# Accumulating the wide second product in PSUM over all panels, and turning v on VectorE instead of TensorE

### Which function is being tuned?

```python
h = jnp.maximum(_layernorm(x, axis=-1), 0.0)          # x is 5120 x 64, float32
u = par_u[0] * par_u[1] * (diag_u[:, None] * h[:2048] @ W_u) + h[:2048]
i = par_i[0] * par_i[1] * (diag_i[:, None] * h[2048:] @ W_i) + h[2048:]
e = jnp.concatenate([u, i], axis=0)
v = adj.T @ e                                         # adj is 5120 x 5120, float32
z = adj @ v
x + (z - mean(z)) * rsqrt(var(z) + eps) * gamma + beta + h
```

### What does the change do?

Panel 0's v is still transposed by TensorE. For panels 1 to 9 VectorE turns v in blocks of 32 x 32 (`turn_v`), and ScalarE (12 copies) and GpSimd (4 copies) spread it. The wide sums stay in four PSUM banks over panels 0 to 8, and VectorE takes them out once (`take_wide`). The narrow sums of a panel go to the free halves of the v banks and to two spare banks. TensorE's order in a period is now: eight pairs of panel p, narrow part and wide part of p - 1 in a row, twelve pairs of p. v of a panel is summed in two halves of a bank; ScalarE keeps the first (`keep_v`) and VectorE adds the second.

```diff
     TAKE_AT = 16
-    LAST_STEP = 2 * (PANELS - 1)
...
             for p in range(1, PANELS):
                 for k in range(GROUPS):
                     if p >= 2:
-                        sp.wait_ge(step_done, 2 * (p - 2) + (1 if k < 2 * WIDE // LOAD else 2))
+                        sp.wait_ge(wide_done if k < 2 * WIDE // LOAD else narrow_done, p - 1)
                     load(p, k)
...
+            pool.wait_ge(gamma_ready, 1)
+            for p in range(1, PANELS):
+                pool.wait_ge(v_turned, p)
+                at_least(pool, wide_done, p - 1)
+                at_least(pool, narrow_done, p - 1)
+                for g in range(G // 2, G):
+                    for half_d in range(2):
+                        rows, blocks = v_part(p, 1, half_d, g)
+                        at_least(pool, v_pooled, G * (p - 1) + 2 * (g - G // 2) + half_d)
+                        nc.gpsimd.tensor_copy(rows, blocks).then_inc(v_pooled, 1)
...
+            def keep_v(p):
+                act.wait_ge(pair_added, PAIRS * p + WIDE_AT)
+                if p < PANELS - 1:
+                    act.wait_ge(narrow_done, p)
+                act.wait_ge(v_turned, p - 1)
+                nc.scalar.copy(v_first[:], v_sum[p % 2][:, 0:W // 2]).then_inc(v_kept, 1)
+            def repeat_v(p):
+                act.wait_ge(v_turned, p)
+                at_least(act, wide_done, p - 1)
+                at_least(act, narrow_done, p - 1)
+                for g in range(G // 2 if p == PANELS - 1 else G):
+                    for half_d in range(2):
+                        rows, blocks = v_part(p, 0, half_d, g)
+                        last = nc.scalar.copy(rows, blocks)
+                last.then_inc(v_ready, 1)
+                for g in range(G // 2):
+                    for half_d in range(2):
+                        rows, blocks = v_part(p, 1, half_d, g)
+                        last = nc.scalar.copy(rows, blocks)
+                last.then_inc(v_ready, 1)
...
+            take_first_v()
+            move_first_v()
+            for p in range(1, PANELS):
+                if p > 1:
+                    keep_v(p)
                 repeat_v(p)
...
+            def turn_v(p):
+                dve.wait_ge(pair_added, PAIRS * (p + 1))
+                at_least(dve, v_ready, 2 * (p - 1))
+                at_least(dve, v_pooled, G * (p - 1))
+                rows = v_t[:].rearrange("p j c -> p (j c)")
+                if p == 1:
+                    dve.wait_ge(v_flipped, 1)
+                    nc.vector.transpose(rows, v_sum[1][:, 0:W // 2]).then_inc(v_turned, 1)
+                else:
+                    dve.wait_ge(v_kept, p - 1)
+                    nc.vector.tensor_tensor(rows, v_sum[p % 2][:, W // 2:W], v_first[:], ALU.add).then_inc(v_added, 1)
+                    dve.wait_ge(v_added, p - 1)
+                    nc.vector.transpose(rows, rows).then_inc(v_turned, 1)
...
+            def take_wide():
+                dve.wait_ge(wide_done, PANELS - 1)
+                for g in range(G):
+                    nc.vector.tensor_copy(h_acc[:, 0:WIDE, g, :], h_sum[g][:].rearrange("p (t r) -> p t r", r=SQ)
+                                          ).then_inc(h_taken, 1)
+            def take_narrow(p):
+                dve.wait_ge(narrow_done, p + 1)
+                at_least(dve, v_kept, p)
+                at_least(dve, h_taken, G * p)
...
+            for p in range(1, PANELS - 1):
+                ahead = WIDE_AT if p > 1 else 0
+                turn(p, 0, ahead)
+                take_narrow(p - 1)
+                turn(p, ahead, TAKE_AT)
+                turn_v(p)
                 turn(p, TAKE_AT, PAIRS)
+            last_p = PANELS - 1
+            turn(last_p, 0, WIDE_AT)
+            take_wide()
+            turn(last_p, WIDE_AT, TAKE_AT)
+            turn_v(last_p)
+            dve.wait_ge(v_turned, PANELS - 1)
+            for g in range(G // 2, G):
+                for half_d in range(2):
+                    rows, blocks = v_part(last_p, 0, half_d, g)
+                    nc.vector.tensor_copy(rows, blocks).then_inc(v_shared, 1)
+            turn(last_p, TAKE_AT, PAIRS)
+            take_narrow(last_p - 1)
...
+            def add_pairs(p, first, end, split):
                 if first == 0:
-                    at_least(pe, v_taken, p - 1)
+                    at_least(pe, v_taken, 1 if p > 1 else 0)
+                    at_least(pe, v_turned, p - 2)
+                    at_least(pe, h_taken, 1 if p == 1 else G * (p - 1))
+                if first == split:
+                    pe.wait_ge(v_kept, p - 1)
+                    pe.wait_ge(h_taken, G * p)
                 for u in range(first, end):
                     if p == 0:
                         pe.wait_ge(first_in[u], 16)
-                    elif 2 * u % LOAD == 0:
+                    elif 2 * u % LOAD == 0 or u == first:
                         pe.wait_ge(adj_in[p % 2][2 * u // LOAD], 16 * (p // 2 + p % 2))
+                    part = v_sum[p % 2][:, 0:W // 2] if u < split else v_sum[p % 2][:, W // 2:W]
                     for t in range(2 * u, 2 * u + 2):
                         for h in range(2):
...
-            def flip_v(p):
-                pe.wait_ge(v_taken, p + 1)
...
-                    last = nc.tensor.transpose(v_flip[:, P * k:P * k + P], v_t[:, P * k:P * k + P], ident[:])
+                    last = nc.tensor.transpose(spare[0][:, P * k:P * k + P],
+                                               v_t[:].rearrange("p j c -> p (j c)")[:, P * k:P * k + P], ident[:])
                 last.then_inc(v_flipped, 1)
...
+            def wide_sums(p, g, j, first, end):
+                for h in range(2):
+                    last = nc.tensor.matmul(
+                        h_sum[g][D * h:D * h + D, 0:WIDE * SQ].rearrange("d (b t r) -> d b t r", b=2, r=SQ),
+                        block_of(p, g, j), wide_rows(p, h, g, j), start=p == 0 and first, stop=p == PANELS - 2 and end)
+                return last
...
+            def wide_step(p):
+                pe.wait_ge(pair_turned, PAIRS * p + WIDE)
+                pe.wait_ge(v_pooled, G * p)
+                pe.wait_ge(v_ready, 2 * p)
+                for j in range(BLOCKS):
+                    for g in range(G):
+                        last = wide_sums(p, g, j, False, j == BLOCKS - 1)
+                last.then_inc(wide_done, 1)
+            def narrow_step(p):
+                pe.wait_ge(pair_turned, PAIRS * p + PAIRS)
+                at_least(pe, v_pooled, G * p)
+                at_least(pe, v_ready, 2 * p)
+                for k in range(BLOCKS // 2):
+                    for g in range(G):
+                        for h in range(2):
+                            j = BLOCKS // 2 * h + k
+                            last = nc.tensor.matmul(
+                                rest_sums(p, g)[D * h:D * h + D].rearrange("d (t r) -> d t r", r=SQ),
+                                block_of(p, g, j), rows_of(p, 2 * WIDE, NARROW, g, j),
+                                start=k == 0, stop=k == BLOCKS // 2 - 1)
+                last.then_inc(narrow_done, 1)
...
+            last_p = PANELS - 1
+            flip_first_v()
+            first_wide_step()
+            narrow_step(0)
+            add_pairs(1, 0, PAIRS, PAIRS)
+            for p in range(2, PANELS):
+                add_pairs(p, 0, WIDE_AT, WIDE_AT)
+                if p < last_p:
+                    narrow_step(p - 1)
                 wide_step(p - 1)
-                add_pairs(p, ahead, PAIRS)
-                pe.wait_ge(h_taken, G * (2 * p - 1))
-                pe.wait_ge(pair_turned, PAIRS * p)
-                narrow_step(p - 1, h_sum, range(G)).then_inc(step_done, 1)
-                flip_v(p)
-            last_p = PANELS - 1
+                add_pairs(p, WIDE_AT, PAIRS, WIDE_AT)
+            pe.wait_ge(h_taken, SUMS - G)
+            narrow_step(last_p - 1)
...
+            pe.wait_ge(v_shared, G)
             pe.wait_ge(pair_turned, PAIRS * last_p + HALF)
-            half_step(last_p, 0, early, range(G)).then_inc(step_done, 1)
...
+            half_step(0, early, range(BLOCKS)).then_inc(last_done, 1)
+            pe.wait_ge(h_taken, SUMS)
             pe.wait_ge(pair_turned, PAIRS * last_p + WIDE)
```

More of the change, by code:

```diff
@@ L31, in build @@
     CHUNKS = T // CHUNK
-    JB = W // P
     NARROW = T - 2 * WIDE
@@ L36, in build @@
     assert 2 * D == P and TU * P == NU and TU % CHUNK == 0 and NARROW == CHUNK and 2 * WIDE % LOAD == 0
-    WIDE_AT = 4
+    WIDE_AT = 8
     TAKE_AT = 16
-    LAST_STEP = 2 * (PANELS - 1)
+    JB = W // P
+    BLOCKS = W // SQ
+    SUMS = G * PANELS
     with ExitStack() as ctx:
@@ L60, in build @@
         h_acc = sb("h_acc", [P, WIDE + NARROW, G, SQ])
-        v_rep = sb("v_rep", [P, G, JB, D])
-        v_t = sb("v_t", [P, W // 2])
+        v_rep = sb("v_rep", [P, 2, BLOCKS, D])
+        v_t = sb("v_t", [P, BLOCKS // 2, SQ])
+        v_first = sb("v_first", [P, W // 2])
         ident = sb("ident", [P, P])
@@ L81, in build @@
```

(164 more changed lines are left out.)

### Where does the old version spend its time?

The page is one execution under the profiler, slowest core; times in us unless marked ns, Lnnn a source line. Parts: engine busy times, 40 slices in busy tenths (PEclk is TensorE's granted clock), DMA queues, the critical chain, the costliest instruction groups (busy, mean ns, idle before and its releaser), DMA issues.

```text
span 389.7 us, 12437 instructions
## 1 busy us (share of the span) xinstructions
PE 373.7 (96%) x5826; PEld 221.8 (57%) x5826; DVE 289.6 (74%) x339; ACT 60.0 (15%) x157; POOL 39.6 (10%) x50
## 2 busy tenths in 40 slices
PE   4997999999999999999999999999999999999992
PEld 4663456645654664466456536644664574467982
DVE  6999359965982989398569829883985799298546
ACT  5511300400040013004000400220040004002221
POOL 4746600000000000000000000000000000000055
PEclk9999999999999999999999999999999999999999
DMA  8999999995993899299759939992996699200012
GB/s 273 390 386 382 387 385 385 384 386 200 388 386 143 295 387 384 68 394 386 255 193 387 385 119 333 386 359 84 391 387 226 224 387 385 89 2 2 5 57 81
DMA packets 55603, 108.39 MB, mean 278 GB/s; under 512 B 2528, under 2 KB 3552, under 8 KB 55552
## 3 DMA queue, kind: packets, MB, share of 16 engines
q1 hardware_dynamic: 54976, 107.49, 75.6%
q10 hardware_dynamic: 448, 0.05, 0.1%
q0 software_dynamic: 128, 0.07, 0.1%
HBM read 106.29 MB, written 1.31 MB: 276 GB/s over the span
## 4 chain that ended last, share of the span: by engine, by line
PE 88%; SPq 6%; DMA 3%; DVE 1%; ACT 1%; issue 0%
PE v_sum L571 41%; PE h_sum L600 32%; PE h_sum L627 8%; SPq L194 5%; DMA work<-adj_dram 3%; PE h_sum L614 2%; PE v_sum L614 2%; PE v_flip L579 1%; SPq L191 1%; PE h_sum L671 1%; PE v_sum L671 1%; PE v_sum L627 0%; PE h_sum L697 0%; DVE fin L510 0%; DVE h_acc L474 0%
## 5 line engine op out<-in xcount | busy, mean ns | idle before, releaser
L407 DVE STREAM_TRANSPOSE work<-work 128x1024 f32<-128x1024 f32 x200 | 227.6, 1207 | 0.0
L571 PE MATMUL v_sum<-work,e 128*64 128x256 f32 x1600 | 178.8, 381 | 1.6 <-DMA work<-adj_dram 1.6
L571 PEld LDWEIGHTS v_sum<-work,e 128*64 128x64 f32 x1600 | 112.6, 137 | 67.1 <-issue 10.0
L600 PE MATMUL h_sum<-work,v_rep 32*64 32x512 f32 x2304 | 125.9, 589 | 0.6 <-ACT v_rep L340 0.6
L600 PEld LDWEIGHTS h_sum<-work,v_rep 32*64 32x64 f32 x2304 | 51.3, 132 | 70.5 <-issue 69.8
L421 DVE TENSOR_TENSOR h_acc<-h_sum,h_acc 128x512 f32<-128x512 f32 (+1 forms) x64 | 31.2, 550 | 72.1 <-PE h_sum L600 59.5
L332 ACT COPY v_t<-v_sum 128x256 f32<-128x256 f32 x10 | 3.7, 372 | 261.6 <-PE v_sum L571 261.6
L280 POOL TENSOR_TENSOR work<-work,gamma 128x512 f32<-128x512 f32 x4 | 5.1, 1270 | 330.5 <-DVE work L489 330.5
L627 PE MATMUL h_sum<-work,v_rep 32*64 32x256 f32 x1184 | 37.2, 377 | 0.0
L627 PEld LDWEIGHTS h_sum<-work,v_rep 32*64 32x64 f32 x1184 | 27.9, 131 | 7.0 <-issue 3.5
L346 ACT COPY v_rep<-v_flip 32x256 f32<-32x256 f32 x80 | 29.0, 363 | 1.2
(11 more groups left out here) (95 smaller groups left out, 136.1 us busy)
## 6 DMA issues: line engine op xcount, KB each, us to landing
work<-adj_dram SPq DMA_DIRECT2D x90, 1024.0 KB, 14.1
work<-adj_dram SPq DMA_DIRECT2D x20, 512.0 KB, 12.0
xr<-x_dram SPq DMA_DIRECT2D x5, 256.0 KB, 4.4
out_dram<-xr SPq DMA_DIRECT2D x8, 128.0 KB, 1.8
out_dram<-xr SPq DMA_DIRECT2D x1, 256.0 KB, 2.1
gamma<-L_gnn_ln_gamma_dram POOLq DMA_DIRECT2D x1, 32.0 KB, 5.0
beta<-L_gnn_ln_beta_dram POOLq DMA_DIRECT2D x1, 32.0 KB, 5.7
w_two<-L_gnn_W_u_dram ACTq DMA_DIRECT2D x1, 16.0 KB, 3.2
```

What stands on the lines that cost most here:

```text
L407: nc.vector.transpose(pair, pair).then_inc(pair_turned, 1)
L571: last = nc.tensor.matmul(v_sum[p % 2][D * h:D * h + D, 0:W // 2], e[:, t, :], work[:, p % 2, t, W // 2 * h:W // 2 * h + W // 2], start=t ...
L600: last = nc.tensor.matmul(h_sum[g][D * h:D * h + D, 0:WIDE * SQ].rearrange("d (b t r) -> d b t r", b=2, r=SQ), v_rep[SQ * g:SQ * g + SQ, s ...
```

### What were the times without the change?

| what | value |
|---|---|
| time, median of 3 (lowest, highest) | 390.94 us (390.92, 391.34) |
| the profiled execution, its time and its span | 391.52 us, 389.7 us |
| PE busy | 373.7 us (96%) |
| DVE busy | 289.6 us (74%) |
| ACT busy, POOL busy | 60.0 us, 39.6 us |
| one transpose of a pair by DVE (L407), in a row of ten | 1.14 us |
| DVE's add of 128x256 sums (L421), one of four | 0.36 us |
| POOL on 128x512 and on 128x64 f32 (L259, L274) | 1.27 us and 0.33 us |
| memory traffic | 108.39 MB; 384 to 390 GB/s in most full slices of the span |
| last narrow part ends, first matmul of the last panel's second product | at 357.71 us, at 358.55 us |

### What was expected?

The prediction took TensorE to set the time, its pieces following without a gap; 5.8 us removed less 3.4 us added gave a net gain of 2.4 us, forecast as 388.4 us, range 387.1 to 390.6 us.

### Did it help?

Slower: a run takes 1.4% more time than it did.

| | before | after |
|---|---|---|
| median (lowest, highest) | 391.14 us (390.92, 391.61), 4 runs | 396.63 us (394.81, 397.86), 4 runs |
| span of the profiled execution | 389.7 us | 396.0 us |
| mean granted clock in the span | 0.998 | 0.993 |
| PE busy | 373.7 us | 374.0 us |

The ratio is 1.0135, with a 95% interval of 1.0088 to 1.0182. The forecast was 388.4 us, in a range from 387.1 to 390.6 us.

What follows compares the result with a forecast made beforehand.

Steps and rivals of the forecast that it cites:

- the rest should stay hidden: Spreading v and loading the next panel beside TensorE's work; claimed to add nothing, with eight pairs covering about 7.2 us.
- The removed work: Work taken off TensorE's path: transposes, a wait, split runs of pairs and changeovers; together 5.8 us saved.
- the transposes of v: Eight TensorE transposes of v at 0.37 us each, removed from the path; 3.0 us saved.
- joined runs of pairs: Twenty pairs in one run take 17.42 us, in two 17.57 us; joining them over nine panels saves about 1.2 us.
- narrow and wide part in a row: Each of eight periods loses a changeover between these parts, an estimated 0.1 us each; 0.8 us saved.
- the wait of 0.84 us ahead of the last panel's second product: At the last panel, the ninth transpose with the wait behind it goes; 0.84 us saved.
- The emptying of the wide banks: Ahead of panel 9's last twelve pairs TensorE waits until VectorE empties four wide banks; 2.6 us added with signals.
- The smaller added waits: Two panel 1 costs: its pairs wait for the first narrow sum, about 0.5 us, and its v is late, 0.3 us.
- The late v of panel 1: VectorE's sixteen turns come out behind panel 1's pairs, v is two us late and slack is used up; 0.3 us added.
- The wait for the first narrow sum: Panel 1's pairs wait for the first narrow sum to be taken; about 0.5 us added.
- The strongest way to the other side: Spread of v over 7.2 us or late loads, one us missed in eight periods: 396.5 us; slower by over 0.2%: chance 0.12.
- GpSimd's four copies: GpSimd's share of spreading v during eight pairs, estimated at 0.75 us each, ending before ScalarE's copies near 5.6 us.

### Why was the prediction wrong?

**The main cause: TensorE ran out of instructions.** The changed kernel took 396.63 us instead of 391.14, where 388.4 was forecast. In its profiled execution TensorE lost 6.0 us in the wide parts of panels 1 to 7. It stopped, with gaps of up to 1.02 us, at places that lie whole multiples of 256 instructions apart, because the fetch of the next 256 had not come. With three of every four tiles of the loads for panels 2 to 9 left out, and the program the same, all these parts took 13.73 us and the kernel 391.07 us, 5.6 us less. With the program shifted by 64 instructions and the data the same, the stops moved by 32 matmul rows, into other periods. Both are needed: instructions that are used up fast, and a fetch that the loads delay. The failed step of the prediction is its claim that, beside the waits it priced, "the rest should stay hidden": it looked at operands and buffers and put the supply of instructions at nothing. That supply cost 6.0 us in the wide parts and about 1.0 us in the first narrow part.

**Why the kernel before did not suffer.** This part is argued from counts in the traces and was not tested by a run of its own. A block of 256 instructions is nearly all weight loads and matmuls, 128 of each. The stream changes block at a boundary, and row n is the n-th matmul of a part. The narrow part uses it up in 3.64 us, the wide part in 6.87 us, the pairs in 13.8 us. Before, the narrow part was followed by the transpose and four pairs; now by the wide part. If a boundary lies in the narrow part, at row n, the next one lies at about row n of what follows. The second and third columns are the time from one boundary to the next, counted in the traces of the kernel with a quarter of the loads and of the full kernel:

| boundary at narrow row | with a quarter of the loads | kernel after | fetch starts behind the boundary, kernel after |
|---|---|---|---|
| 10 | 3.66 us | 5.29 us | 2.70 us |
| 20 | 3.88 us | 5.91 us | 3.40 us |
| 44 | 4.52 us | 5.72 us | 3.25 us |
| 69 | 5.15 us | 5.60 us | 3.01 us |
| 79 | 5.37 us | 5.86 us | 3.25 us |
| 103 | 6.01 us | 6.01 us | 3.27 us |
| 113 | 6.44 us | 6.44 us | 3.06 us |

A fetch takes about 1.1 us, and in the five stalled rows TensorE goes on 1.4 to 1.6 us after it: 3.1 + 1.1 + 1.5 = 5.7 us. Rows at which 256 instructions last less than that are filled up to it, the others are untouched. In the kernel before, the same count gives 4.00, 5.06, 6.70, 6.78, 7.58, 8.01, 8.22 and 8.27 us for the eight boundaries in narrow parts ahead of the last one; the two short ones had fetches that started 1.51 and 1.99 us behind the boundary, and so were in time or nearly. The loads filled the DMA engines there as well (384 and 387 GB/s), and why these two fetches started earlier is open. So 5.7 us is what the stalled rows of the kernel after show, and not a fixed time.

The Trainium skill, "Runtime: NRT & Kernel Launch", section "Instruction fetch mechanics", states that instructions are refilled in blocks of 16 KiB, 256 instructions, fetched while the current block runs. This case's traces agree: 16,384 bytes per fetch, and gaps at whole multiples of 256 instructions. The same section calls the cost of crossing a boundary mostly hidden. Here 6.0 us of it were not, and the measurement decides.

**The removed work: right.** The prediction took 5.8 us off the path (the transposes of v, joined runs of pairs, narrow and wide part in a row). Undisturbed periods became 35.50 - 34.79 = 0.71 us shorter, 5.0 us over seven periods, and the wait of 0.84 us ahead of the last panel's second product is gone as well. Two sums of the prediction slipped by little: 0.15 us saved on joined pairs in nine panels is 1.4 us and not 1.2, and 390.94 - 2.4 is 388.5 and not 388.4.

**The emptying of the wide banks: right as a wait, too small as a cost.** The prediction had 2.6 us for it; 2.69 us were measured. It left out that the clock can fall behind such a wait. In the profiled execution the twelve pairs behind it took 12.27 us, and 10.51 us without the wait. With the wait taken away alone the kernel took 392.87 us. So the term is 4.45 us in an execution in which the clock falls. It does not always fall: with the program shifted by 64 instructions TensorE idled the same 2.69 us, the clock stayed at 1.00, and the twelve pairs took 10.58 us.

**The smaller added waits: one right, one short.** The late v of panel 1 was put at 0.3 us and cost 0.36. The wait for the first narrow sum was put at 0.5 us and measured 0.60; but ahead of it, in the first narrow part, the same kind of stop (ahead of matmul 121, at a boundary) made the part 4.66 us long instead of 3.64, about 1.0 us more, also with a quarter of the loads, since panel 1 was still loaded in full then.

**The strongest way to the other side: right in size by luck, wrong in mechanism.** The prediction allowed for 396.5 us, if the spread of v or the next panel's loads came late by 1 us in each of eight periods. Neither did: the spread ended 0.9 us ahead of its use, GpSimd's four copies took 1.77 us where 3.0 were estimated, and no pair of panels 2 to 9 waited for a load. That 396.5 lies beside the measured 396.63 is luck: the time was lost elsewhere, in the supply of instructions and in the slow clock.

**The sum.** Without the stalls and the slow clock the profiled execution would be 396.0 - 6.0 - 1.0 - 1.8 = 387.2 us of span, 2.5 us below the 389.7 us of before; that is nearly the gain of 2.4 us that the prediction had.

### What carries over to other kernels?

Where TensorE runs many short matmuls, count its instructions per microsecond: a block of 256 that is used up faster than the next one comes beside full loads (5.3 to 5.9 us in the stalled rows here) costs the rest as a stall. The chain of waits names it "issue", or shows only a part that is too long. Putting two short-matmul stages side by side can lose more there than it gains in changeovers, so look at what comes next to the fastest stage. And an idle time of TensorE of 2.7 us can bring a slow clock behind it: it added 1.8 us in the profiled execution, and nothing in that of the shifted program.

### What did the runs show of the hardware that was not expected?

- A fetch of TensorE's instructions started 2.7 to 3.4 us behind a boundary in the narrow part while the adj loads kept the DMA engines full, and within 0.9 us of it with a quarter of the loads.
- A stall costs more than its gap. The wide part with the 1.01 us gap at 230.47 lost 2.07 us. Matmul for matmul against the kernel with a quarter of the loads, 1.22 us of that lie at rows 8 to 16, 0.05 us behind them, and 0.79 us in the last eight rows; in between the pace is the same. In the undisturbed part matmuls start eight at a time, every 0.43 us. Behind the stop the groups of eight are out of step with the part, and its last four matmuls start in two further groups, at 244.35 and 244.78 us.
- Sixteen float32 matmuls of 128x128 by 128x8 took 6.99 us at the head of the program, 0.22 us for each of the 32 instructions, though they compute next to nothing and the granted clock was 1.00 there.
- In that kernel the clock fell behind one idle time and not behind another: after 2.97 us without a matmul it was 0.61 from 43.3 to 47.3 us, and after 2.69 us it was 1.00 from 352.8 to 356.3 us.
